# Turning one attention item in eight with VectorE blocks and SBUF to SBUF transfers

**Profiler page.** The page is one execution under the profiler, slowest core; times in us unless marked ns, Lnnn a source line. Parts: engine busy times, 40 slices in busy tenths (PEclk is TensorE's granted clock), DMA queues, the critical chain, the costliest instruction groups (busy, mean ns, idle before and its releaser), DMA issues.

```text
span 4134.1 us, 91629 instructions
## 1 busy us (share of the span) xinstructions
PE 4064.5 (98%) x31104; PEld 2701.2 (65%) x31104; DVE 3279.0 (79%) x5636; ACT 2962.9 (72%) x5313; POOL 857.9 (21%) x1873
## 2 busy tenths in 40 slices
PE   6999999999999999999999999999999999999998
PEld 3666666666666666666666666666666666666665
DVE  3787878878788787887878888787887888878786
ACT  3776867767677676867768677686776867768675
POOL 1122122221122212222211222121222122211222
PEclk8999999999999999999999999999999999999999
DMA  4332333424234242333423333243332334323331
GB/s 127 85 111 74 105 93 105 120 68 110 81 103 120 69 113 81 102 112 83 119 68 102 105 91 111 74 113 95 94 109 72 107 95 108 110 74 99 94 78 37
DMA packets 268419, 394.55 MB, mean 95 GB/s; under 512 B 61200, under 2 KB 147344, under 8 KB 267920
## 3 DMA queue, kind: packets, MB, share of 16 engines
q1 hardware_dynamic: 259216, 362.07, 32.7%
q0 software_dynamic: 8704, 26.22, 1.8%
HBM read 161.56 MB, written 25.17 MB: 45 GB/s over the span
## 4 chain that ended last, share of the span: by engine, by line
PE 97%; ACT 1%; issue 1%; DVE 1%; SPq 0%; DMA 0%; POOL 0%; DVEq 0%; ACTq 0%; POOLq 0%
PE ps_turn L531 34%; PE ps_out L552 19%; PE ps_scores L519 17%; PE ps_shared L462 12%; PE ps_shared L494 6%; PE ps_shared L482 6%; PE ps_out L503 2%; PE ps_shared L472 1%; SPq L326 0%; ACT probs L631 0%; DMA x_in<-in_x 0%; DVE probs_turned L710 0%; ACT x_turned L614 0%; DMA w_even<-in_weights 0%; ACT probs_turned L640 0%
## 5 line engine op out<-in xcount | busy, mean ns | idle before, releaser
L687 DVE CUSTOM_DVE_ANT_0 probs<-ps_scores,adj_sb,factors 128x1024 f32<-128x1024 f32 x1536 | 1966.7, 1280 | 145.8 <-PE ps_scores L519 116.3
L631 ACT ACTIVATE probs<-probs,neg_max 128x1024 f32<-128x1024 f32 x1536 | 1760.0, 1146 | 116.8 <-DVE neg_max L687 113.4
L531 PEld LDWEIGHTS ps_turn<-ident,probs 128*128 128x128 f32 x12288 | 1385.6, 141 | 537.9 <-issue 378.1
L531 PE MATMUL ps_turn<-ident,probs 128*128 128x128 f32 x12288 | 1628.7, 275 | 9.1 <-ACT probs_turned L640 3.8
L640 ACT ACTIVATE probs_turned<-ps_turn 128x512 f32<-128x512 f32 x1536 | 917.7, 597 | 856.3 <-PE ps_turn L531 840.7
L710 DVE COPY probs_turned<-ps_turn 128x512 f32<-128x512 f32 x1536 | 1055.1, 687 | 463.4 <-PE ps_turn L531 448.5
L519 PE MATMUL ps_scores<-k_stack,q_stack 128*128 128x512 f32 x3072 | 1201.4, 472 | 18.9 <-issue 10.6
L552 PE MATMUL ps_out<-probs_turned,values 128*32 128x256 f32 x12288 | 821.6, 385 | 0.8 <-ACT probs_turned L640 0.8
L519 PEld LDWEIGHTS ps_scores<-k_stack,q_stack 128*128 128x128 f32 x3072 | 498.9, 191 | 166.7 <-issue 81.0
L552 PEld LDWEIGHTS ps_out<-probs_turned,values 128*32 128x32 f32 x12288 | 321.2, 109 | 412.2 <-issue 247.0
L333 POOL TENSOR_TENSOR part_lo<-part_lo,part_hi 128x512 f32<-128x512 f32 x188 | 241.8, 1286 | 1446.4 <-ACT part_hi L610 1274.5
(11 more groups left out here) (39 smaller groups left out, 1603.3 us busy)
## 6 DMA issues: line engine op xcount, KB each, us to landing
adj_sb<-in_adj SPq DMA_DIRECT2D x64, 1024.0 KB, 5.2
k_stack<-part_hi SPq DMA_DIRECT2D x768, 64.0 KB, 2.0
k_stack<-part_lo SPq DMA_DIRECT2D x768, 64.0 KB, 2.0
q_stack<-part_hi SPq DMA_DIRECT2D x760, 64.0 KB, 2.0
q_stack<-part_lo SPq DMA_DIRECT2D x760, 64.0 KB, 2.0
out<-res POOLq DMA_DIRECT2D x126, 192.0 KB, 2.5
x_in<-out SPq DMA_DIRECT2D x66, 192.0 KB, 3.4
x_in<-in_x SPq DMA_DIRECT2D x64, 192.0 KB, 3.3
```

Source lines behind the costliest of these rows:

```text
L531: last = nc.tensor.transpose(ps_turn[:, half, P * k:P * (k + 1)], probs[:, n % RING, HALF * half + P * k:HALF * half + P * (k + 1)], ident[:])
L631: nc.scalar.activation(probs[:, n % RING, :], probs[:, n % RING, :], ACT.Exp, bias=neg_max[:, c % 2, col:col + 1], scale=-1.0, accum_out=r ...
L687: nc.vector.tensor_tensor_reduce(out=probs[:, n % RING, :], in0=ps_scores[:, n % 2, :], in1=adj_sb[:, qt, :], scale=consts[:, fr.odd, 0:1] ...
```

**Timings so far.**

| what | value |
|---|---|
| median of three (lowest to highest) | 4137.07 us (4134.19 to 4138.72) |
| span of the profiled execution | 4134.1 us |
| TensorE matmuls busy | 4064.5 us, 98% |
| TensorE share of the chain that ended last | 97% |
| VectorE busy | 3279.0 us, 79% |
| ScalarE busy | 2962.9 us, 72% |
| GpSimd busy | 857.9 us, 21% |
| granted TensorE clock in the middle | 1.00 of full speed (2.4 GHz) |
| DMA | 394.55 MB, mean 95 GB/s |

**Computes.**

```python
q = (x @ Wq.T).reshape(b, n, 12, 32); k = (x @ Wk.T).reshape(b, n, 12, 32); v = (x @ Wv.T + bv).reshape(b, n, 12, 32)
a = einsum('bqhd,bkhd->bhqk', q, k) * 384 ** -0.5 + f * adj[:, None]      # f = 2 in layer 0, 1 in layer 1
p = nan_to_num(softmax(where(all(a == 0, -1), -inf, a), axis=-1))
o = einsum('bhqk,bkhd->bqhd', p, v).reshape(b, n, 384)
x = layernorm(x + o @ Wo.T + bo)
```

**Change tried.** Item 0 of each chunk is no longer turned by TensorE. VectorE turns all its 32x32 blocks in place of its copy (`turn_blocks`), and regroups them in the same pass. That leaves each block on the partitions of its queries; so GpSimd begins 16 transfers from SBUF to SBUF (4 source bands of 32 partitions to 4 target bands, 32 rows of 1 KB each), which put the keys on the partitions. TensorE's weighted sum reads this item from the new tile, whose key order fits no single access pattern with the neighbouring item, so head 0's matmul of 256 moving columns becomes two of 128. ScalarE's and VectorE's copies of that item go away. The scratch for software transfers is set to 4096 bytes, and two tiles of 4 and 8 KB a partition are added.

```diff
+TURN_ITEMS = CHUNK - 1
+SLOT_SHUFFLE = 3
+SHUFFLE_TARGETS = {0: (0,), 1: (1,), 2: (2,), 3: (3,)}
...
+def is_block(n):
+    return n % CHUNK == 0
...
+        probs_blocks = sb("probs_blocks", [P, TOKENS])
+        blocks_moved = sb("blocks_moved", [P, 2, QUADRANTS, QUADRANT_KEYS])
...
+        def shuffle(eng, eng_settled, fr, n, targets):
+            for step, quadrants in targets.items():
+                item, off = before(n, SLOT_SHUFFLE + step)
+                c = item // CHUNK
+                if item % CHUNK or not fr.has(off) or not (fr.cur or off == -1):
+                    continue
+                if step == min(targets):
+                    wait(eng, blocks_ready, fr.count(CHUNKS, CHUNKS * off + c + 1))
+                    settle(eng, fr, eng_settled)
+                    wait(eng, pv_ready, fr.count(CHUNKS, CHUNKS * off + c - 1))
+                    settle(eng, fr, eng_settled)
+                for a, b in itertools.product(range(QUADRANTS), quadrants):
+                    eng.dma_start(blocks_moved[HEAD * b:HEAD * (b + 1), c % 2, a, :],
+                                  probs_blocks[HEAD * a:HEAD * (a + 1), QUADRANT_KEYS * b:QUADRANT_KEYS * (b + 1)])\
+                        .then_inc(shuffled[b], 16)
...
 weighted_sum (TensorE)
+                    for b in range(QUADRANTS):
+                        pe.wait_ge(shuffled[b], shuffled_chunks(fr, CHUNKS * off + c + 1))
...
-                        last = nc.tensor.matmul(ps_out[HEAD * h:HEAD * (h + 1), 0:PAIR_Q], values[:, k, col:col + HEAD],
-                                                probs_turned[:, item:item + 2, k, :],
-                                                start=(k == 0), stop=(k == TILES - 1))
+                        parts = [(0, PAIR_Q, probs_turned[:, item:item + 2, k, :])]
+                        if h == 0:
+                            parts = [(0, P, blocks_moved[:, c % 2, :, HEAD * k:HEAD * (k + 1)]),
+                                     (P, PAIR_Q, probs_turned[:, item + 1, k, :])]
+                        for q0, q1, keys in parts:
+                            last = nc.tensor.matmul(ps_out[HEAD * h:HEAD * (h + 1), q0:q1], values[:, k, col:col + HEAD],
+                                                    keys, start=(k == 0 and q0 == 0), stop=(k == TILES - 1 and q1 == PAIR_Q))
...
 frame (TensorE)
-                    if fr.has(off) and (fr.cur or off == -1):
+                    if not is_block(item) and fr.has(off) and (fr.cur or off == -1):
                         turn_probs(fr, item, off)
...
 frame (ScalarE)
-                    if fr.has(off) and (fr.cur or off == -1):
+                    if not is_block(item) and fr.has(off) and (fr.cur or off == -1):
                         move_turned(fr, item, off)
...
+            def turn_blocks(fr, n, off):        # VectorE
+                dve.wait_ge(probs_ready, fr.count(ITEMS, ITEMS * off + n + 1))
+                for b in range(QUADRANTS):
+                    wait(dve, shuffled[b], shuffled_chunks(fr, CHUNKS * off + n // CHUNK))
+                nc.vector.transpose(probs_blocks[:].rearrange("p (b k j) -> p k b j", b=QUADRANTS, j=HEAD),
+                                    probs[:, n % RING, :].rearrange("p (k b i) -> p k b i", b=QUADRANTS, i=HEAD))\
+                    .then_inc(blocks_ready, 1)
...
 frame (VectorE)
-                        move_turned(fr, item, off)
+                        if is_block(item):
+                            turn_blocks(fr, item, off)
+                        else:
+                            move_turned(fr, item, off)
...
 frame (GpSimd), between widen and the stores
+                    shuffle(pool, pool_settled, fr, n, SHUFFLE_TARGETS)
...
-    nc = bacc.Bacc("TRN2", target_bir_lowering=False, num_devices=1)
+    nc = bacc.Bacc("TRN2", target_bir_lowering=False, num_devices=1, dynamic_dma_scratch_size=4096)
```

More of the change, by code:

```diff
@@ L22 @@
+import itertools
 from contextlib import ExitStack
@@ L54 @@
 SLOT_SUM = CHUNK + 3
+TURN_ITEMS = CHUNK - 1
+TURNS_OF_FRAME = CHUNKS * TURN_ITEMS
+QUADRANTS = P // HEAD
+QUADRANT_KEYS = TOKENS // QUADRANTS
+SLOT_SHUFFLE = 3
+SHUFFLE_TARGETS = {0: (0,), 1: (1,), 2: (2,), 3: (3,)}
 SLOT_INVERSE = SLOT_SUM + PIECES - 1
@@ L193, in item_of, with turn_of @@
     return chunk // CHUNKS_OF_GROUP, (n % CHUNK) // 2, 2 * (chunk % CHUNKS_OF_GROUP) + n % 2
+def is_block(n):
+    return n % CHUNK == 0
+def turn_of(n):
+    return TURN_ITEMS * (n // CHUNK) + n % CHUNK - 1
 def before(n, lag):
@@ L270, in build @@
         moved_b = sem("moved_b")
+        blocks_ready = sem("blocks_ready")
+        shuffled = [sem(f"shuffled{b}") for b in range(QUADRANTS)]
         pv_ready = sem("pv_ready")
@@ L334, in split_lo, with shuffled_chunks @@
                               ALU.subtract).then_inc(lo_ready, 1)
+        def shuffle(eng, eng_settled, fr, n, targets):
[13 more added lines that the diff above has]
+                        .then_inc(shuffled[b], 16)
+        def shuffled_chunks(fr, count):
+            return fr.count(16 * QUADRANTS * CHUNKS, 16 * QUADRANTS * count)
         @block.sync
@@ L525, in turn_probs @@
             def turn_probs(fr, n, off):
+                m = TURNS_OF_FRAME * off + turn_of(n)
                 pe.wait_ge(probs_ready, fr.count(ITEMS, ITEMS * off + n + 1))
                 for half, (moved, turned) in enumerate(((moved_a, turned_a), (moved_b, turned_b))):
-                    wait(pe, moved, fr.count(ITEMS, ITEMS * off + n))
+                    wait(pe, moved, fr.count(TURNS_OF_FRAME, m))
                     for k in range(TILES // 2):
@@ L539, in weighted_sum @@
                 if piece == 0:
-                    pe.wait_ge(moved_a, fr.count(ITEMS, ITEMS * off + CHUNK * (c + 1)))
-                    pe.wait_ge(moved_b, fr.count(ITEMS, ITEMS * off + CHUNK * (c + 1)))
+                    pe.wait_ge(moved_a, fr.count(TURNS_OF_FRAME, TURNS_OF_FRAME * off + TURN_ITEMS * (c + 1)))
+                    pe.wait_ge(moved_b, fr.count(TURNS_OF_FRAME, TURNS_OF_FRAME * off + TURN_ITEMS * (c + 1)))
+                    for b in range(QUADRANTS):
+                        pe.wait_ge(shuffled[b], shuffled_chunks(fr, CHUNKS * off + c + 1))
                     wait(pe, out_moved, fr.count(CHUNKS, CHUNKS * off + c))
@@ L635, in move_turned @@
             def move_turned(fr, n, off):
-                act.wait_ge(turned_a, fr.count(ITEMS, ITEMS * off + n + 1))
-                if n % GROUP == 0:
+                act.wait_ge(turned_a, fr.count(TURNS_OF_FRAME, TURNS_OF_FRAME * off + turn_of(n) + 1))
+                if n % GROUP == 0 or is_block(n - 1):
                     wait(act, pv_ready, fr.count(CHUNKS, CHUNKS * off + (n - PT_RING) // CHUNK + 1))
@@ L682, in shift @@
                 dve.wait_ge(scores_ready, fr.count(ITEMS, n + 1))
-                wait(dve, turned_b, fr.count(ITEMS, n + 1 - RING))
+                last, off = before(n, RING)
+                if is_block(last):
+                    wait(dve, blocks_ready, fr.count(CHUNKS, CHUNKS * off + last // CHUNK + 1))
+                else:
+                    wait(dve, turned_b, fr.count(TURNS_OF_FRAME, TURNS_OF_FRAME * off + turn_of(last) + 1))
                 settle(dve, fr, dve_settled)
@@ L705, in move_turned @@
             def move_turned(fr, n, off):
-                dve.wait_ge(turned_b, fr.count(ITEMS, ITEMS * off + n + 1))
-                if n % GROUP == 0:
+                dve.wait_ge(turned_b, fr.count(TURNS_OF_FRAME, TURNS_OF_FRAME * off + turn_of(n) + 1))
+                if n % GROUP == 0 or is_block(n - 1):
                     wait(dve, pv_ready, fr.count(CHUNKS, CHUNKS * off + (n - PT_RING) // CHUNK + 1))
```

**Outcome.** The edit saved 2.8% of the run time.

| | before | after |
|---|---|---|
| median of the runs (lowest to highest) | 4135.74 us (4131 to 4139 over all runs of it) | 4022.6 us (4018.03 to 4023.57) |
| ratio, 95% interval | 1 | 0.9722 (0.9709 to 0.9736) |
| span of the profiled execution | 4134.1 us | 4016.3 us |

The kernel got 113 us faster. The ratio differs a little from the quotient of the two medians (0.9727), so a difference of a few us between two kernels is given both ways where it matters.

The account below looks back on a forecast made before the run. TensorE was taken to bound the kernel: 152 us off for the turn, 115 us on for the cut, net 37 us less, plus 5 us for VectorE: 4137 - 37 + 5 = 4105 us, range 4040 to 4215.

Parts of the forecast that it names:

- What bounds the kernel: Whole kernel: TensorE, 98% busy and 97% of the chain, alone counts as long as the other engines keep up.
- The turn removed, forecast 152 us: TensorE's turn of item 0: eight transposes, 0.79 us a chunk, leave the path over 192 chunks, 152 us less.
- The cut of head 0's product, forecast 115 us: TensorE's weighted sum: eight more matmuls a chunk, 63 ns spacing gives 97 us; put at 75 ns each, 115 us more.
- The strongest rival, 4190 us: Weighted sum: head 0's second half delays next bands, 130 ns a matmul, 200 us; 4190 us; chance of slower overall 0.40.
- VectorE, forecast 5 us: VectorE: drops a 687 ns copy, adds a pass near 1280 ns, mostly in idle time; 5 us more on the path.
- GpSimd and the transfers, forecast nothing: GpSimd: 16 starts at 0.67 us, 10.7 us a chunk, done before the weighted sum eight slots later; no cost added.

**Why the forecast had the direction right and the size wrong.**

The main cause of the gain: TensorE bounds this kernel, and the change takes one turn in eight off it, at a small price there. With that turn left out and nothing put in its place the kernel took 3989.5 us instead of 4133.7 us, 144 us less; the whole change took 4022.6 us, 113 us less, so what it puts in the turn's place gives back about 33 us: 18.5 us for the cut of head 0's product in two and 14.7 us for VectorE's pass over the blocks and GpSimd's transfers together. The main cause of the miss: the forecast charged 115 us for the cut, which cost 21.5 us when it was made alone.

- **What bounds the kernel**: the forecast took TensorE as the only engine that counts, at 98% busy and 97% of the chain of work that ended last. This held in the main. In the kernel after that chain has 88% TensorE, 4% issue and 3% VectorE, so other engines have come close to it.
- **The turn removed, forecast 152 us** (0.79 us from the start of its eight transposes to the start of the next group, 192 times): 144 us measured, so this spacing was the right thing to read. The 8 us that are missing agree with new short waits: with the turn left out, TensorE waited 10.5 us for VectorE's copies and 4.2 us for ScalarE's before it turned the next items, against 1.4 and 3.8 us before.
- **The cut of head 0's product, forecast 115 us: the step that failed.** Made alone in the kernel before, the cut took 21.5 us (4155.3 against 4133.7 us); taken back in the kernel after, it gave 18.5 us. The forecast took the 1.00 us of a piece (a quarter of a chunk's weighted sum), divided it by the piece's 16 records in the trace, and charged the 8 extra products of a chunk at that quotient of 63 ns and more. Both halves of this were wrong. First, a product stands in the trace as two records (12288 records for 6144 products), so a piece has 8 products and the quotient would be 125 ns a product. Second, such a quotient is a price only where work runs one after another. Here it does not: a record lasts 385 ns in the mean, and in the trace of the kernel before, four records, one of each head, start within 0.02 us and the next four 0.24 us later. Head 0's records of 128 columns start about 0.11 us apart (2006.48, 2006.59), where the records of 256 columns started 0.22 to 0.24 us apart. So its band needs about as long for the same columns as before, and the piece grows only from 1.00 to 1.03 us. Asking "does the cut add columns to the longest band?" would have given nearly zero; 0.03 us x 4 pieces x 192 chunks = 23 us is what was there. The Trainium skill, page "TensorEngine Tiling (Array Packing)", section "Key Properties", states that different tiles can run weight loads and matmuls in parallel; the trace agrees, with the other heads' first records 0.01 us behind head 0's first.
- **The direction was in part luck**: with the records counted rightly and the same rule of price the cut would have come to 8 x 125 ns x 192 = 192 us and the sum to 4137 - 152 + 192 + 5 = 4182 us, slower than before. The wrong count hid half of the wrong rule.
- **The strongest rival, 4190 us, that head 0's second half would hold up the other bands**: refuted. In the trace of the kernel after, the other three heads start at 2006.36 us while head 0's second half starts at 2006.59 us, although it comes first in the program. It put an extra product at 130 ns; with head 0's product cut alone an extra product cost 14 ns, and with the products of all four heads cut, 32 more a chunk, the kernel took 42 us more, 7 ns each.
- **VectorE, forecast 5 us**: its pass over the blocks takes 1240 ns, as forecast from the 1280 ns of its pass over the scores, and it does delay TensorE a little. VectorE's pass and the transfers cost 14.7 us together; as they were added, TensorE's waits for VectorE's copies rose from 10.5 us (20 times) to 20.1 us (41 times). With the pass cut to an eighth the kernel took 4010.0 us, 9 us less by the ratios and 13 us by the medians, at the edge of the intervals; TensorE then waited for VectorE's copies 20 times, where it waits 37 times in the kernel after. So the pass is the likelier owner of most of the 14.7 us, and the forecast was two or three times too low on it.
- **GpSimd and the transfers, forecast nothing**: this held within what can be measured. A start took 508 ns and not the 0.67 us of the store, so the 16 take 8.1 us of a chunk of 20.9 us. Without them the kernel took 4015.9 us, 3 us less by the ratios and 7 us by the medians, inside the interval of the kernel after; and in the trace of the kernel after TensorE has no wait that ends with one of these transfers. A transfer landed 2.0 us after its start. The Trainium skill, page "DMA: Bandwidth & Descriptors", section "Anatomy of one DMA — SWDGE (gpsimd) path", has a fit of 2.0 us and the bytes over 436 KB a microsecond, by which an estimate for 32 KB is 2.1 us; the trace agrees with its 2.0 us.

The three parts, -144 us for the turn, +14.7 us for the pass and the transfers, +18.5 us for the cut, are steps from one kernel to the next, so they add up to the whole change by the way they were taken and are no check of it. What checks them are the parts measured another way: the cut alone in the kernel before cost 21.5 us beside the 18.5 us, and the pass cut to an eighth (9 to 13 us less) and the transfers left out (3 to 7 us less), each by itself, make 12 to 20 us beside the 14.7 us. With 21.5 us in place of 115 us for the cut the forecast's own sum would have been 4137 - 152 + 22 + 5 = 4012 us, 11 us from the measured 4022.6 us.

**What to carry to other kernels.**

Before a matmul is priced by the time between starts, see whether several run at once: where bands of the array worked side by side, a group's length went here by the columns of a band and not by the number of matmuls, and a cut that kept the columns of a band cost 7 to 14 ns a product. Count the instructions of the program beside the records of the trace first, since one fp32 product may be two records. And when the engine that bounds the kernel has a slot emptied, expect to give back some of the gain in waits for the engines behind it, here 8 of 152 us, which the kernel with the work simply left out shows at once.

**What the runs showed of the hardware that was not expected.**

Matmuls on different 32-column bands of TensorE pass one another: a record of another band started 0.23 us before one that stands ahead of it in the program (2006.36 against 2006.59 us). An fp32 product of the weighted sum is two records, its 128-column records about 0.11 us apart in the band. A software transfer of 32 rows of 1 KB took GpSimd 508 ns to start, one of 128 rows of 1.5 KB 656 ns in the mean of the kernel before and 597 ns in the kernel after: a quarter of the rows cost more than three quarters of the time.
